# Routing of six token tiles moved into attention's last slots, ranks summed in one bank, first rows reloaded ahead of the last scatter

### Which function is being tuned?

```python
h = _L0_tok_ref(x, W, b, pos_emb)
h = h + _L0_attn_ref(_layernorm(h), ...)
h = h + _L0_ffn_ref(_layernorm(h), ...)

def _L0_ffn_ref(x, gate_w, gate_bias, w1, w3, w2, sw1, sw3, sw2):
    ...
    scores = jax.nn.softmax((xt @ gate_w.T).astype(jnp.float32), axis=-1)
    _, idx = jax.lax.top_k(scores + gate_bias, TOPK)
    weights = jnp.take_along_axis(scores, idx, axis=1)
    for e in range(N_EXPERTS):
        gate_e = jnp.sum(jnp.where(idx == e, weights, 0.0), axis=1)
        h = jax.nn.silu(xt @ w1[e].T) * (xt @ w3[e].T)
        y = y + gate_e[:, None] * (h @ w2[e].T)
    z = jax.nn.silu(xt @ sw1.T) * (xt @ sw3.T) @ sw2.T
    return (y + z).reshape(shape)
```

### Which lines change?

Softmax, comparison and selection of tiles 0 to 5 run on VectorE in attention's slots 7 and 8, those of tiles 6 and 7 behind them. A running sum over the six tiles lets two matmuls give their ranks, and all ranks and counts come to stand in one bank, accumulated there; the totals' copy, product and reduction on VectorE are gone. Of a token's two experts, choice 1 is the higher numbered one. The shared expert's pieces change places in the programs of VectorE and TensorE. In the tail, first rows (choice 0) are loaded once all but the last slot tile are scattered, in two loads of four tiles, second rows behind the last scatter, in four loads on two queues; the sum of the routed rows on TensorE for tiles 6 and 7 is gone.

```diff
-PIECES = ((LATE, 2), (0, 2), (2, 2), (4, 2))
+PIECES = (LATE, 4, 0, 2)
+LAST = SLOT_TILES - 1
+AHEAD = 6
...
+        def second_rows(engine, n):
+            engine.wait_ge(sct[LAST % RING], 16 * (LAST // RING + 1))
+            engine.dma_start(routed(1, PIECES[n]), y_tok[:, PIECES[n]:PIECES[n] + 2, 1, :]).then_inc(yg_in[2 + n], 16)
...  SyncE
             for r in range(RING):
-                sp.wait_ge(sct[r], 16 * len(range(r, SLOT_TILES, RING)))
-            for r, (a, n) in enumerate(PIECES):
-                sp.dma_start(yg[r], y_tok[:, a:a + n]).then_inc(yg_in[r], 16)
+                sp.wait_ge(sct[r], 16 * len(range(r, LAST, RING)))
+            for n in (1, 0):
+                sp.dma_start(routed(0, 4 * n, 4), y_tok[:, 4 * n:4 * n + 4, 0, :]).then_inc(yg_in[n], 16)
+            second_rows(sp, 0)
+            second_rows(sp, 1)
...  ScalarE, tail
             shared(LATE)
+            for r in range(RING):
+                act.wait_ge(sct[r], 16 * len(range(r, LAST, RING)))
+            second_rows(act, 2)
+            second_rows(act, 3)
+            shared_T(LATE)
             shared(LATE + 1)
-            shared_T(LATE)
...  VectorE
+            def less_best(a, b):
+                d = of_tiles(a, b)[0]
+                step(nc.vector.tensor_reduce(mx[:, a:b], lg[:, a:b, :], AX.X, ALU.max))
+                nc.vector.tensor_tensor(d, lg[:, a:b, :], bc(mx[:, a:b], E, 2), ALU.subtract).then_inc(s["d_max"], 1)
+
+            def compared(n, a, b):
+                d, p, q = of_tiles(a, b)
+                dve.wait_ge(s["d_exp"], n)
+                step(nc.vector.tensor_reduce(sm[:, a:b], d, AX.X, ALU.add))
+                step(nc.vector.reciprocal(rs[:, a:b], sm[:, a:b]))
+                step(nc.vector.tensor_tensor(p, d, bc(rs[:, a:b], E, 2), ALU.mult))
+                step(nc.vector.tensor_tensor(q, p, bc(row[:, R_BIAS:R_BIAS + E], b - a, 1), ALU.add))
+                r5q, r6q = ...
+                step(nc.vector.tensor_tensor(r5q, bc(q, E, 2), bc(q, E, 3), ALU.is_gt))
+                step(nc.vector.tensor_tensor(r6q, bc(q, E, 2), bc(q, E, 3), ALU.is_equal))
+
+            def selected(a, b, done):
+                ...
+                step(nc.vector.tensor_tensor(r6m, r6m, bc(lt, b - a, 1), ALU.mult))
+                step(nc.vector.tensor_tensor(r5n, r5n, r6n, ALU.add))
+                step(nc.vector.tensor_reduce(rank[:, a * E:b * E], r5n.rearrange("p (a f) -> p a f", f=E), AX.X, ALU.add))
+                nc.vector.tensor_scalar(sel[:, a * E:b * E], rank[:, a * E:b * E], float(TOPK), None, ALU.is_lt).then_inc(s[done], 1)
+                dve.wait_ge(s[done], 1)
+
+            def running(n):
+                for level in (0, 1, 2):
+                    ...  # three shifted additions
+                m.then_inc(s["sel_a"], 1)
...  slot(c)
                 if c == TILES - 1:
                     shared_up(1)
+                    less_best(0, AHEAD)
...
                 if c == TILES:
                     shared_add(0)
-                    low_part(4)
+                    selected(0, AHEAD, "sel_0")
+                    running(AHEAD * E)
                 run(logits, c - 1)
+                if c == TILES - 1:
+                    compared(1, 0, AHEAD)
...
-                if c in (4, 5, 6, 7):
+                if c in (4, 5, 6):
                     low_part(c - 4)
...  behind the slots
-            (softmax, comparison, ranks by k, for all eight tiles)
-            shared_add(1)
-            shared(2)
+            less_best(AHEAD, TILES)
+            compared(2, AHEAD, TILES)
+            selected(AHEAD, TILES, "sel_b")
+            number, higher = ss, mx
+            step(... number = sel * (expert + 1)); step(... higher = max)
+            step(... isk[1] = number == higher); step(... isk[0] = sel - isk[1])
+            of_chosen(1, pp)
             dve.wait_ge(s["cnt_ps"], 1)
-            step(nc.vector.tensor_copy(tot, bank[7][:, G:2 * G]))
-            step(nc.vector.tensor_tensor(r5q, bc(tot_t, TILES, 1), bc(lt2, E, 2), ALU.mult))
-            step(nc.vector.tensor_reduce(pre, r5v, AX.X, ALU.add))
-            step(nc.vector.tensor_tensor(slot, cum, pre, ALU.add))
-            step(nc.vector.tensor_reduce(ne, tot_t, AX.X, ALU.add))
...
-            step(nc.vector.tensor_scalar(off128, off, float(P), None, ALU.mult))
-            step(nc.vector.tensor_tensor(e3(slot), e3(slot), bc(off128, TILES, 1), ALU.add))
-            shared(3)
+            step(nc.vector.scalar_tensor_tensor(e3(slot_of), bc(off, TILES, 1), float(P), e3(cum), ALU.mult, ALU.add))
+            shared(2)
+            of_chosen(0, slot_of)
...
                 nc.vector.tensor_tensor(lane1[n], ..., ALU.is_equal).then_inc(s["lanes"], 1)
+            shared_add(1)
+            shared(3)
             shared_add(2)
             shared(4)
-            low_part(5)
+            low_part(3)
...
             nc.vector.tensor_scalar(ti[:], tf[:], float(E - 1), None, ALU.min).then_inc(s["et_ok"], 1)
+            low_part(4)
+            low_part(5)
+            shared(5)
             shared_add(3)
-            shared(5)
...  tail
             shared(LATE)
+            lower(0)
+            lower(1)
             shared(LATE + 1)
+            lower(2)
+            lower(3)
+            for n, a in enumerate(PIECES):
+                dve.wait_ge(yg_in[2 + n], 16)
+                dve.wait_ge(s["f_add"], n + 1)
+                a2 = acc[:, a:a + 2, :]
+                nc.vector.tensor_tensor(a2, a2, routed(1, a), ALU.add).then_inc(s["f_ok"], 1)
...  TensorE
                 if c == TILES + 1:
                     shared_up(2, 1)
+                    ranks_ahead()
                     shared_down(1)
...
-            shared_up(3, 0)
-            pe.wait_ge(s["route"], 13)
-            product(bank[7][:, 0:G], [(cst[:, C_TRI:C_TRI + P], rt[:, 5, :])])
-            product(bank[7][:, G:2 * G], [(cst[:, C_ONE:C_ONE + P], rt[:, 5, :])]).then_inc(s["cnt_ps"], 1)
-            shared_up(3, 1)
+            counted()
+            shared_up2(3)
             shared_t(2)
             shared_up2(4)
             shared_down(2)
-            shared_t(3)
-            shared_up2(5)
-            shared_down(3)
             ...  (the table: 16 products that wait for lanes)
+            shared_t(3)
+            shared_up2(5)
+            shared_down(3)
             shared_t(4)
             shared_down(4)
-            shared_t(LATE - 1)
...
             gathered(0)
             gathered(1)
+            shared_t(LATE - 1)
             shared_down(LATE - 1)
...  tail
             shared_up2(LATE)
-            shared_up2(LATE + 1)
+            shared_up(LATE + 1, 0)
             shared_t(LATE)
-            pe.wait_ge(yg_in[0], 16)
-            for g in (LATE, LATE + 1):
-                routed_sum(g)
+            shared_up(LATE + 1, 1)
+            shared_down(LATE)
             shared_t(LATE + 1)
-            shared_down(LATE)
             shared_down(LATE + 1)
```

More of the change, by code:

```diff
@@ L173, in build @@
         sml = sb("sml", [P, 8, E])
+        ZERO = 4 * E
+        runs = sb("runs", [P, 3, ZERO + G])
+        chosen_v = runs[:, 0, ZERO:]
+        RANKS, COUNTS = 2 * P, 2 * P + G
         kk = sb("kk", [P, TOPK * G])
@@ L215, in build, with routed @@
         what_v = what[:, 0:NCH * 2 * SLOT_TILES].rearrange("p (c n j) -> p c n j", c=NCH, n=2)
-        yg = [blk_flat[:, a * TOPK * D:(a + n) * TOPK * D].rearrange("p (g k d) -> p g k d", g=n, k=TOPK) for a, n in PIECES]
+        def routed(k, a, n=2):
+            at0 = NB * P * 2 + (k * TILES + a) * D
+            return blk_flat[:, at0:at0 + n * D].rearrange("p (g d) -> p g d", g=n)
         def added(engine, g):
             if g < LATE:
-                engine.wait_ge(s["f_ok"], g // 2 + 1)
+                engine.wait_ge(s["f_ok"], PIECES.index(g // 2 * 2) + 1)
             else:
@@ L232, in build @@
             sh_ps0 sh_ps sh_tanh sh_gate sh_ok hsT_ps hsT_ok z_ps acc_ok
-            route d_max d_exp cnt_ps lanes tab_ps tok_ok row_ok et_ok w_high w_low
+            route no_runs sel_0 sel_a sel_b d_max d_exp cnt_ps lanes tab_ps tok_ok row_ok et_ok w_high w_low
             gat0 gat1 gat2 gat3 xgT_ps xgT_hi xgT_ok eh_ps e_tanh e_gate eh_ok ehT_ps ehT_hi ehT_ok y_ps y_ok
-            sct0 sct1 sct2 sct3 yg0 yg1 yg2 yg3 f_add f_ok out_a out_b""".split()
+            sct0 sct1 sct2 sct3 yg0 yg1 yg2 yg3 yg4 yg5 f_add f_ok out_a out_b""".split()
         s = {n: sem(n) for n in names}
@@ L243, in build @@
         sct = [s[f"sct{r}"] for r in range(RING)]
-        yg_in = [s[f"yg{r}"] for r in range(len(PIECES))]
+        yg_in = [s[f"yg{r}"] for r in range(2 + len(PIECES))]
+        y_tok = y_rows[0:TOKENS * TOPK, :].rearrange("(g p k) d -> p g k d", p=P, k=TOPK)
+        def second_rows(engine, n):
+            engine.wait_ge(sct[LAST % RING], 16 * (LAST // RING + 1))
+            engine.dma_start(routed(1, PIECES[n]), y_tok[:, PIECES[n]:PIECES[n] + 2, 1, :]).then_inc(yg_in[2 + n], 16)
         PAIRS = TILES // 2
@@ L330, in _ @@
```

(115 more changed lines are left out.)

### What did one profiled run look like?

One profiled execution on the slowest core, in us unless ns is written; L12 is line 12 of the kernel. 1 busy time (PEld: TensorE's weight loads), 2 busy tenths in 40 slices (PEclk: granted clock), 3 DMA queues, 4 the chain that ended last, 5 costly groups with the idle time before them and its releaser, 6 DMA issues.

```text
span 213.9 us, 4115 instructions
## 1 busy us (share of the span) xinstructions
PE 198.9 (93%) x1418; PEld 148.5 (69%) x1418; DVE 147.1 (69%) x393; ACT 97.1 (45%) x250; POOL 79.2 (37%) x117
## 2 busy tenths in 40 slices
PE   7866999999999999999879997999999999999993
PEld 3644677777878767557445686788888888886472
DVE  0246477887878788687699997499955566663264
ACT  2002674646566677657283301344444555454220
POOL 9234331415142333110200005647777777535100
PEclk9999999999999999999999999999999999999999
DMA  6991145456737253555200001312333234311395
GB/s 218 361 398 51 18 116 121 153 130 180 232 69 205 48 175 73 158 109 201 76 0 0 0 3 39 111 49 75 100 102 108 97 103 104 100 54 51 122 333 183
DMA packets 28867, 25.82 MB, mean 121 GB/s; under 512 B 19120, under 2 KB 22192, under 8 KB 28720
## 3 DMA queue, kind: packets, MB, share of 16 engines
q1 hardware_dynamic: 24480, 16.80, 26.9%
q0 software_dynamic: 2208, 6.03, 9.2%
q10 hardware_dynamic: 2160, 2.74, 3.7%
HBM read 19.39 MB, written 6.16 MB: 119 GB/s over the span
## 4 chain that ended last, share of the span: by engine, by line
PE 67%; DVE 13%; DMA 9%; ACT 4%; issue 2%; POOL 2%; ACTq 1%; SPq 0%; DVEq 0%; POOLq 0%
PE bank L894 39%; PE bank L900 9%; PE bank L915 8%; PE bank L972 7%; DMA xt<-xp 4%; DMA blk<-y_rows 3%; PE bank L1095 2%; DVE we13l L706 2%; PE bank L1139 2%; ACT blk L458 1%; DVE kr L858 1%; DMA qc<-xn_rows,tb 1%; DMA y_rows<-ks,tb 1%; DVE we2l L706 1%; DVE kr L855 1%
## 5 line engine op out<-in xcount | busy, mean ns | idle before, releaser
L358 POOL TENSOR_TENSOR st<-st,cst 128x1 f32<-128x1 f32 x24 | 14.6, 608 | 63.4 <-DVE st L591 63.4
L894 PE MATMUL bank<-wgs,xn2T 128*128 128x512 f32 (+1 forms) x96 | 33.1, 476 | 0.0
L894 PE MATMUL bank<-we13h,xgT 128*128 (+1 forms) x92 | 29.2, 399 | 0.3 <-DVE we13l L706 0.3
L458 ACT ACTIVATE blk<-bank,cst 128x256 f32<-128x256 f32 x64 | 25.1, 483 | 7.5 <-PE bank L900 7.5
L405 POOL DMA_INDIRECT qc<-xn_rows,tb x12 | 12.5, 1041 | 30.8 <-DVE tb L832 27.4
L915 PE MATMUL bank<-wemb,xt 128*128 128x256 f32 x96 | 23.2, 383 | 0.6 <-DMA xt<-xp 0.6
L894 PEld LDWEIGHTS bank<-wgs,xn2T 128*128 128x128 f32 x96 | 15.7, 191 | 10.7 <-issue 10.5
L855 DVE SCALAR_TENSOR_TENSOR kr<-qr,bank 128x256 f32<-128x256 f32 x23 | 9.7, 420 | 16.7 <-ACT qr L550 16.7
L894 PE MATMUL bank<-we2h,ehT 128*128 (+1 forms) x92 | 20.5, 304 | 0.0
L550 ACT ACTIVATE qr<-bank 128x256 f32<-128x256 f32 x23 | 8.8, 384 | 24.7 <-PE bank L894 24.7
L915 PEld LDWEIGHTS bank<-wemb,xt 128*128 128x128 f32 x96 | 17.5, 192 | 3.7 <-DMA xt<-xp 1.0
(11 more groups left out here) (146 smaller groups left out, 407.9 us busy)
## 6 DMA issues: line engine op xcount, KB each, us to landing
we<-w_e SPq DMA_DIRECT2D x8, 512.0 KB, 4.1
xt<-xp SPq DMA_DIRECT2D x7, 384.0 KB, 4.1
we<-w_e SPq DMA_DIRECT2D x8, 256.0 KB, 4.6
blk<-y_rows SPq DMA_DIRECT2D x4, 512.0 KB, 5.3
wgs<-w_gs SPq DMA_DIRECT2D x1, 1032.0 KB, 10.0
v_rows<-blk ACTq DMA_DIRECT2D x8, 128.0 KB, 3.0
blk<-v_rows SPq DMA_DIRECT2D x64, 16.0 KB, 2.3
xn_rows<-xn SPq DMA_DIRECT2D x8, 128.0 KB, 2.1
```

Source lines behind the costliest of these rows:

```text
L358: nc.gpsimd.tensor_tensor(st[u][:, src + 1:src + 2], st[u][:, src:src + 1], cst[:, C_MHALF:C_MHALF + 1], ALU.pow).then_inc(s[tag + "_rstd" ...
L458: m = nc.scalar.activation(kx[u][:, :, hd, :], pj[u][1][:, 0:D].rearrange("p (a k) -> p a k", k=T), ACT.Copy, scale=cst[:, C_HEAD + hd:C_H ...
L894: m = nc.tensor.matmul(dst, a, b, start=n == 0, stop=n == len(pairs) - 1)
```

### What were the times without the change?

| | before |
|---|---|
| median time | 215.82 us |
| profiled execution, its own time | 215.76 us |
| its span in the trace | 213.9 us |
| TensorE (PE) busy | 198.9 us, 93% |
| VectorE (DVE) busy | 147.1 us, 69% |
| ScalarE (ACT) busy | 97.1 us, 45% |
| GpSimd (POOL) busy | 79.2 us, 37% |
| PE's share of the chain of waits | 67% |
| DMA's share of the chain of waits | 9% |

### Did it help?

The edit cost 4.1% of the run time.

The changed kernel takes 224.59 us (median of four, 224.25 to 225.14), against 215.88 us before in the same comparison. The ratio is 1.041, with a 95% interval of 1.037 to 1.045: 8.7 us slower. The forecast was 219.6 us, within 217.0 to 222.2. In some executions of several kernels here (3 of 19 of the kernel before in a later comparison) TensorE's mean granted clock is 0.992 and the time some 1.2 us above that kernel's others, so a median can lie some tenths high.

What follows compares the result with a forecast made beforehand. TensorE, held by tile 1's late addition, was to set the expert loop's start, and to bound the loop, whose length stays. 215.8 + 5.5 (later loop start) - 1.7 (tail) = 219.6 us, range 217.0 to 222.2.

Steps and rivals of the forecast that it cites:

- The direction: Whole kernel: slower than before, 219.6 us against 215.8; slower given 0.80, within 1% 0.10, faster by over 1% 0.10.
- the cause of the wait: Routing stage: shared tile 1's addition, now behind the lanes, holds TensorE at shared tile 3's first product, about 113 to 120.4.
- The lead of the routing: VectorE's routing before the expert loop: with six tiles done ahead, lanes ready near 120.0, 5.7 us sooner.
- the last logits: Last attention slots: some 5 us of added comparing, selecting and running sums hold up the last logits by 0.9 us.
- 22.0 us from the end of the wait to the expert loop: TensorE from shared tile 3's second half product: 24.0 us before, about 2 less; from 120.4 the loop starts at 142.4.
- idle for the gather: TensorE ahead of the expert loop: about 2 us of the old 24.0 read as gather idle time, now covered.
- 1.7 us back in the tail: Tail: routed sum on TensorE (1.99 us) gone, first rows loaded early; VectorE ends at 209.5, not 211.24, 1.7 us back.

### Why was the prediction wrong?

**The direction and the cause of the wait were right.** The forecast was slower, because one addition, that of the shared expert's tile 1, was put behind the whole routing computation on VectorE, while TensorE needs the bank that it reads. Measured, TensorE stood 7.41 us for that addition (the forecast: from about 113 to 120.4; it started again at 120.21). With the addition alone put back early the kernel took 215.9 us and not 224.6; with the addition alone put late in the old kernel it took 229.5 and not 215.4. That addition, placed late, is the main cause of the measured loss of 8.7 us.

**The lead of the routing was sized well and was no use.** VectorE's lanes were forecast near 120.0 and ended at 119.82, 5.9 us sooner than before; the last logits were forecast 0.9 us late and were 0.5. But TensorE's program still had all the shared work between that point and the expert loop. With the addition in time and the tail of before, the kernel with its routing ahead took 215.6 us, against 215.4 before. The lead can only shorten waits in which TensorE waits for the routing: in the old kernel those were 1.15 us for the choice of experts and 0.5 us for the gather.

**The step that failed: 22.0 us from the end of the wait to the expert loop.** The forecast read it off the old kernel, 24.0 us less 2 that it took to be idle for the gather, and put nothing for the clock and nothing for further waits. Measured it took 25.64 (120.21 to 145.85). Two terms were missing.

- The clock, 2.2 us. While TensorE stood idle its granted clock fell from 2.4 to 1.2 GHz. The four instructions behind the wait took 3.78 us, where they took 1.95 before at the full clock, and from their start to the next product behind the transposes it was 4.43 us and not 2.22. With eight products that nobody reads put into the idle time, which leave the addition as late as it was, the clock read 1.00 throughout, that stretch took 2.26 us, the loop started 2.4 us sooner and the kernel took 222.2 us and not 224.6. The Trainium skill ("TensorE: Matmul & The Clock Gate", section "What's actually happening") says that the throttled state is the default and that activity releases it; the trace agrees, with 0.50 in 120 to 124 us behind the idle time and 1.00 where it was filled. The Trainium skill ("TensorE: Matmul & The Clock Gate", section "HAM oscillation — how this bites in real kernels") tells of a loop in which each wait for DMA leaves the next work at the low clock; here it was one wait, for another engine's addition.
- Waits for ScalarE, 1.3 us. The forecast took TensorE to be without idle time once it ran again. It waited twice, 0.67 us each, for the copy of transposed activations between a transpose and the product that uses it. In the old kernel one such wait was there too, of 0.67 us. At the other place the transposes of the gathered rows lay between; the new order puts them ahead, and nothing hides the copy. The old kernel's idle time in this stretch was 1.83 us, and only 0.50 of it was for the gather: the other two parts were 0.67 us for ScalarE and 0.66 for VectorE. So covering the gather could not take away 2.

The work itself was sized well (24.0 less 1.83 is 22.2). With both terms, 22.0 becomes 25.5, against 25.64 measured. The loop starts 9.0 us later and not 5.5: 7.4 of waiting and 2.2 of clock, less a remainder of 0.6. In the remainder, TensorE's other waits from 105 us on fell from 3.0 to 1.3 us, while it came to this stage 0.2 us later and had three products for the six tiles' ranks more, which with what else was added to the counting took about 0.7; I have not measured these alone.

**The second step that failed: 1.7 us back in the tail.** It came from TensorE's own work: with the sum of routed rows (1.99 us) gone, TensorE's last product was to end 12.8 us behind the last expert product on the chain of waits (196.27 before, 205.25 after), and VectorE with one addition 0.4 behind that. The product ended 13.2 behind (205.25 to 218.44), so that part nearly held. But VectorE's last addition ended 1.2 us behind the product and not 0.4. The two tiles' sum had gone from TensorE to VectorE, which now does eight additions of 0.69 us for routed rows where it did six, and was busy nearly without a gap (6.94 of 7.28 us) from the first rows on. The first rows also came little earlier: their loads were issued 3.2 us behind the last expert product on the chain, those of the second rows 4.5 behind, where before all loads were issued from 4.6 on. The same 2 MB are loaded, the DMA engines were busy without a break while they landed (352 GB/s in 210 to 213 us, 316 in 213 to 216), and the last rows that VectorE waited for landed 11.8 us behind that product, and 11.5 before. The stores took 0.4 us longer. From the last expert product on the chain to the end of the span it is 17.5 us, and was 17.6. With tile 1's addition in time, and only the tail different, the kernel took 215.9 us with the new tail and 215.6 with the old one. So what was taken off TensorE was left to VectorE, whose last addition releases the last store. That this is why the gain stayed away is read from the traces; no run took these additions off VectorE.

In sum: 5.5 forecast became 9.0, and 1.7 given back became 0.2 in the traces; 215.8 + 9.0 - 0.2 is 224.6, the measured time.

### What carries over to other kernels?

When a small operation that frees a buffer is moved behind a long computation on its engine, look up who writes that buffer next: here the long computation ended 5.9 us sooner, as it was meant to, and the other engine stood 7.4 us for the addition. A wait that is added to TensorE isn't priced by its length alone; where it is long, add the half-speed products behind it, which cost 2.2 us after 7.4 and after 11.35 us of idle time here, and read the clock row beside the busy row. For a tail, follow the loads, additions and stores to the last byte, and ask which engine takes over the work that the change cuts from another.

### What did the runs show of the hardware?

- The clock's cost was the same behind 7.41 and behind 11.35 us of idle time: the first four instructions took 3.78 us both times, and the stretch to the next product behind the transposes 4.43 us both times, against 2.22 at the full clock. Products whose result nobody read kept it up (1.00 in all stretches from 108 to 128 us).
- The clock also fell without a long wait. In one execution (addition early, old tail) it read 0.74 in 20 to 22 us and 0.50 in 22 to 24, and twelve instructions took 4.23 us there. From 12 us on to there, TensorE's longest wait was 1.05 us. With the addition early and the new tail it had the same waits there, yet the clock stayed at 1.00 and the twelve took 2.75 us. Why it fell is not shown.
- A float32 product of 512 columns shows as two instructions and took 0.87 us (thirty-two instructions, 13.90 us) at the full clock. Counts in a row of the trace are instructions, not calls in the kernel. The Trainium skill ("FP8 and Floating Point Precision", section "TensorE Precision Notes") says that true float32 takes four passes through the array; the runs show the two instructions and the 0.87 us, not the passes.
